# Expert tiles with the transpose a turn ahead, eight result slots, scatters in one piece, prefills on another queue

### What is the reference?

```python
x = L0_attn_x                                   # (4, 512, 128) f32
x = x + 0.5 * _L0_ffn_ref(_layernorm(x), ...)   # attention, then a mixture of experts
x = x + _L0_attn_ref(_layernorm(x), ...)        # causal attention
x = x + 0.5 * _L0_ffn_ref(_layernorm(x), ...)
x = x + 0.5 * _L1_ffn_ref(_layernorm(x), ...)   # dense, two low-rank adapted experts
x = x + _L1_attn_ref(_layernorm(x), ...)        # causal attention
x = x + 0.5 * _L1_ffn_ref(_layernorm(x), ...)

def _L0_ffn_ref(x, ...):
    ...
    x = x + (o @ wo + bo)                       # 16 heads of 8, not causal
    hn2 = _layernorm(x, ln2_g, ln2_b).reshape(-1, h)
    idx = jnp.argmax(hn2 @ gate_w + gate_b, axis=-1)
    mid = jax.nn.relu(jnp.einsum('th,ehf->etf', hn2, w1) + b1[:, None, :])   # 8 experts, 128 -> 512
    y = jnp.einsum('etf,efh->eth', mid, w2) + b2[:, None, :]                 # 512 -> 128
    moe = y[idx, jnp.arange(hn2.shape[0])]
    return x + moe.reshape(b, s, h)
```

### What does the change do?

The transpose of a tile stands one turn earlier in the plan. The expert's number is read into VectorE's register after the copy of the tile before. The four prefills move from SyncE's queue, all at quad 4.0, to ScalarE's, at quads 4.0, 5.0, 6.0 and 7.0. `ysb` has eight slots in place of four and lies in `pt`, where `yall` now has two parts of half its size. The placing is three events in place of one, and the scatters, the norms' steps and the routing have other places in the plan.

```diff
-NY = 4
+NY = 8
-BESIDE = [("lstats", 0.35), ("lrstd", 0.35), ("xfold", 0.45), ("lnorm", 0.7), ("lT", 0.9), ("gate", 1.1)]
-ALONE = [("lstats", 0.15), ("lrstd", 0.15), ("xfold", 0.2), ("lnorm", 0.5), ("lT", 0.65), ("gate", 0.85)]
-
-ROUTE_BESIDE = [("pick", 1.2), ("rank", 1.35), ("place", 1.4)], 1.8, 0.2
-ROUTE_ALONE = [("pick", 0.9), ("rank", 1.15), ("place", 1.2)], 1.6, 0.16
+BESIDE = [("lstats", 0.35), ("lrstd", 0.35), ("xfold", 0.55), ("lnorm", 0.8), ("lT", 1.3), ("gate", 1.7)]
+ALONE = [("lstats", 0.15), ("lrstd", 0.15), ("xfold", 0.25), ("lnorm", 0.55), ("lT", 0.8), ("gate", 1.05)]
+
+ROUTE_BESIDE = [("pick", 2.0), ("rank", 2.5), ("place", 2.7), ("place", 2.9), ("place", 3.1)], 3.2, 0.15
+ROUTE_ALONE = [("pick", 1.1), ("rank", 1.4), ("place", 1.45), ("place", 1.65), ("place", 1.85)], 1.7, 0.005
...
-        jobs += [(up - (0.35 if t < 2 else 2 * TILE - 0.03), "lay", hm, t), (up - (0.3 if t == 0 else 0.05), "tt", hm, t),
+        jobs += [(up - (0.35 if t < 2 else 2 * TILE - 0.03), "lay", hm, t), (up - TILE - 0.05, "tt", hm, t),
                  (up, "up", hm, t), (up + TILE + 0.02, "dn", hm, t), (up + TILE + 0.07, "ysend", hm, t)]
...
-... (4.0, "pads", 0, None), ...
+... *[(4.0 + hm, "pads", hm, None) for hm in range(4)], ...
...
-        yall = ptf[:, YALL_AT:YALL_AT + 2 * TILES * P].rearrange("p (a c) -> p a c", c=P)
+        yall = [ptf[:, at:at + TILES * P].rearrange("p (a c) -> p a c", c=P) for at in (YALL_AT, XS_AT)]
+        ysb = ptf[:, YSB_AT:YSB_AT + NY * P].rearrange("p (a c) -> p a c", c=P)
...
-        ysb = sb("ysb", [P, NY, P])
...
+                elif name == "pads":                      # in ScalarE's program
+                    need(a, const_done, NCONST)
+                    a.dma_start(d["sorted"][n].rearrange("(t p) c -> p t c", p=P), sorted_rows[0])\
+                        .then_inc(prefilled, 16)
...
+            def expert_of(eng, hm, t):
+
+                k_ = SLOTS * (hm % 2) + t
+                return eng.value_load(owner[0:1, k_:k_ + 1], min_val=0, max_val=E - 1)
...
                 elif name == "lay":
-                    v.wait_ge(owner_step, 3 * n + 3)
...
-                    k_ = SLOTS * (n % 2) + at
-                    e = v.value_load(owner[0:1, k_:k_ + 1], min_val=0, max_val=E - 1)
-                    v.tensor_copy(we[:, number_of(n, at) % NWE, :], experts[:, bass.ds(e, 1), :]
+                    v.tensor_copy(we[:, number_of(n, at) % NWE, :], experts[:, bass.ds(next_expert[n], 1), :]
                                   .rearrange("p o c -> p (o c)")).then_inc(laid, 1)
+                    if at + 1 < SLOTS:
+                        next_expert[n] = expert_of(v, n, at + 1)
...
-                elif name == "pads":                      # in SyncE's program
-                    need(sp, const_done, NCONST)
-                    for hm in range(4):
-                        sp.dma_start(d["sorted"][hm].rearrange("(t p) c -> p t c", p=P), sorted_rows[0])                            .then_inc(prefilled, 16)
```

More of the change, by code:

```diff
@@ L120, in routing @@
     steps, scatter, every = how
-    return [(at + after, name, hm, None) for name, after in steps] + \
+    return [(at + after, name, hm, i - 2 if name == "place" else None) for i, (name, after) in enumerate(steps)] + \
         [(at + scatter + every * j, "scatter", hm, j) for j in range(TILES)]
@@ L209, in schedule @@
               for i in range(loads)]
-    first += [(-0.9, "wflip", 0, None), (2.9, "gates", 0, None), (4.0, "pads", 0, None), (8.0, "late", 0, None), (8.6, "late", 1, None)]
+    first += [(-0.9, "wflip", 0, None), (2.9, "gates", 0, None), *[(4.0 + hm, "pads", hm, None) for hm in range(4)], (8.0, "late", 0, None), (8.6, "late", 1, None)]
     first += [(14.2 + 0.15 * f, "flip", f, None) for f in range(FLIPS)] + [(15.2, "perm", 0, None)]
@@ L346, in program @@
         YALL_AT = XS_AT + SLOTS * ROW
+        YSB_AT = YALL_AT + TILES * P
         sorted_rows = [stage[:, 0:SLOTS * ROW].rearrange("p (a c) -> p a c", c=ROW),
                        ptf[:, XS_AT:YALL_AT].rearrange("p (a c) -> p a c", c=ROW)]
-        yall = ptf[:, YALL_AT:YALL_AT + 2 * TILES * P].rearrange("p (a c) -> p a c", c=P)
+        yall = [ptf[:, at:at + TILES * P].rearrange("p (a c) -> p a c", c=P) for at in (YALL_AT, XS_AT)]
+        ysb = ptf[:, YSB_AT:YSB_AT + NY * P].rearrange("p (a c) -> p a c", c=P)
         mid_e = stage[:, 4 * S:6 * S].rearrange("p (a b c) -> p a b c", a=2, c=P)
         hTm = sb("hTm", [P, 2, P])
-        ysb = sb("ysb", [P, NY, P])
         relu = stage[:, 0:2 * S].rearrange("p (a c) -> p a c", a=2)
@@ L876, in over_e @@
                 return t[:, :].rearrange("p (i o) -> p i o", o=1).broadcast_to([P, TILES, E])
+            def expert_of(eng, hm, t):
+                k_ = SLOTS * (hm % 2) + t
+                return eng.value_load(owner[0:1, k_:k_ + 1], min_val=0, max_val=E - 1)
+            next_expert = {}
             for ev in plan:
@@ L991, in dve_program @@
                     for j in range(TB):
-                        v.bn_stats(l_stats[:, j, :], res[:, n % NRES, j, 0:P] if n < 8 else tile(x, n % NB, j))                            .then_inc(ln_stat, 1)
+                        v.bn_stats(l_stats[:, j, :], res[:, n % NRES, j, 0:P] if n < 8 else tile(x, n % NB, j))\
+                            .then_inc(ln_stat, 1)
                     v.wait_ge(ln_stat, 8 * n + 4)
@@ L1029, in dve_program @@
                                   pair_of(ka)[:, 0, 0:(TILES + 1) * E]).then_inc(a_free, 1)
-                elif name == "place":
-                    v.wait_ge(picked, n + 1)
+                elif name == "place" and at == 0:
                     v.wait_ge(a_free, at_a[("rank", n, None)] + 1)
@@ L1040, in dve_program @@
                     step(v.tensor_reduce(first[:, :], more[:, :, 0:E], AX, ALU.add))
+                elif name == "place" and at == 1:
+                    v.wait_ge(picked, n + 1)
                     step(v.scalar_tensor_tensor(score[:, :, :], first[:, :].rearrange("p (o e) -> p o e", o=1)
@@ L1049, in dve_program @@
                     v.tensor_copy(pos[:, n % 2, :], posf[:, :]).then_inc(placed, 1)
+                elif name == "place":
+                    need(v, placed, n + 1)
                     step(v.tensor_tensor(last_e[:, :], first[:, :], ntile[:, :], ALU.add))
@@ L1058, in dve_program @@
                     v.tensor_copy(owner[:, SLOTS * (n % 2):SLOTS * (n % 2 + 1)], ownerf[:, :]).then_inc(owner_step, 1)
-                    need(v, placed, n + 1)
+                    v.wait_ge(owner_step, 3 * n + 3)
+                    next_expert[n] = expert_of(v, n, 0)
                 elif name == "lay":
-                    v.wait_ge(owner_step, 3 * n + 3)
                     need(v, w_rest, 16 * len(rest))
@@ L1079, in dve_program @@
                     need(v, x_folded, n + 1)
-                    v.scalar_tensor_tensor(tiles(x, n % NB), tiles(yall, n % NB), 0.5, tiles(x, n % NB), ALU.mult,
+                    v.scalar_tensor_tensor(tiles(x, n % NB), tiles(yall[n // 2 % 2], n % 2), 0.5, tiles(x, n % NB), ALU.mult,
                                            ALU.add).then_inc(x_moe, 1)
@@ L1290, in sync_program @@
                         sp.dma_start(dst, src, allow_slow_non_contiguous=True).then_inc(gates_loaded, 16)
-                elif name == "pads":
-                    need(sp, const_done, NCONST)
-                    for hm in range(4):
-                        sp.dma_start(d["sorted"][hm].rearrange("(t p) c -> p t c", p=P), sorted_rows[0])                            .then_inc(prefilled, 16)
                 elif name == "late":
                     if n == 0:
-                        sp.dma_start(idx[:, :], d["L1_ffn_top_k_indices"].rearrange("(o k) -> o k", o=1))                            .then_inc(idx_loaded, 16)
+                        sp.dma_start(idx[:, :], d["L1_ffn_top_k_indices"].rearrange("(o k) -> o k", o=1))\
+                            .then_inc(idx_loaded, 16)
                         sp.wait_ge(prefilled, 16 * 4)
@@ L1325, in sync_program @@
                         need(sp, y_sent[r], 16 * len(range(r, (hm + 1) * SLOTS, NY)))
-                    sp.dma_start(tiles(yall, b), d["y_rows"][hm][(b % 2) * S:(b % 2 + 1) * S, :]
+                    sp.dma_start(tiles(yall[hm % 2], b % 2), d["y_rows"][hm][(b % 2) * S:(b % 2 + 1) * S, :]
                                  .rearrange("(t p) c -> p t c", p=P)).then_inc(y_loaded[b], 16)
```

### What does the profiler show before the change?

How to read it: one execution, slowest core, us unless ns; L and a number is a source line. 1 busy time by engine, 2 the same in 40 slices (tenths; PEclk the granted TensorE clock), 3 DMA queues, 4 the chain that set the end, 5 groups by cost and what they waited for, 6 DMA issues and landing times.

```text
span 1141.0 us, 25462 instructions
## 1 busy us (share of the span) xinstructions
PE 941.0 (82%) x10040; PEld 495.8 (43%) x10040; DVE 790.1 (69%) x1424; ACT 678.7 (59%) x1471; POOL 332.6 (29%) x603
## 2 busy tenths in 40 slices
PE   2699698997757699999998989877577779989997
PEld 1123233234646455554323333266564455555454
DVE  4789498853534677878998989444345578888645
ACT  2288586766425377777798867854252227766731
POOL 3543211421434322323233215235231122211100
PEclk9699898989979999999999999998698899999999
DMA  6118341001022221221120100101200212110000
GB/s 189 38 39 143 69 129 31 21 2 40 32 76 72 60 55 38 59 54 35 31 53 25 40 1 21 37 13 36 67 22 26 56 27 62 46 44 4 4 20 18
DMA packets 75384, 52.29 MB, mean 46 GB/s; under 512 B 16546, under 2 KB 72642, under 8 KB 75266
## 3 DMA queue, kind: packets, MB, share of 16 engines
q1 hardware_dynamic: 71444, 43.84, 15.6%
q0 software_dynamic: 2944, 6.05, 1.6%
q10 hardware_dynamic: 878, 0.79, 0.3%
HBM read 13.64 MB, written 11.06 MB: 22 GB/s over the span
## 4 chain that ended last, share of the span: by engine, by line
PE 50%; DVE 17%; issue 14%; ACT 13%; SPq 3%; DMA 2%; POOL 1%; DVEq 0%; another core or an unknown queue 0%; POOLq 0%; ACTq 0%
PE ps L587 13%; PE ps L661 12%; ACT pt L797 7%; DVE negm L957 5%; PE ps L711 5%; PE ps L725 3%; DVE blockm L948 3%; PE ps L617 3%; PE ps L731 2%; PE ps L593 2%; PE ps L717 2%; ACT stage L832 2%; ACT hTm L825 1%; PE ps L621 1%; SPq L1294 1%
## 5 line engine op out<-in xcount | busy, mean ns | idle before, releaser
L797 ACT ACTIVATE pt<-ps 128x512 f32<-128x512 f32 (+1 forms) x896 | 457.5, 566 | 175.7 <-PE ps L587 128.8
L957 DVE TENSOR_REDUCE negm<-ps 128x2 f32<-128x1024 f32 x256 | 301.8, 1219 | 44.4 <-PE ps L587 41.5
L661 PE MATMUL ps<-pt,va 128*32 128x256 f32 (+1 forms) x4352 | 279.4, 346 | 13.1 <-ACT ot L803 5.2
L948 DVE TENSOR_REDUCE blockm<-ps 128x8 f32<-128x1024 f32 (+1 forms) x192 | 195.5, 1042 | 42.4 <-PE ps L587 28.3
L587 PE MATMUL ps<-ks,qs 61*128 61x128 bf16 (+2 forms) x1536 | 174.4, 294 | 38.4 <-DVE negm L957 15.4
L587 PE MATMUL ps<-qs,ks 64*128 64x128 bf16 (+3 forms) x1408 | 170.6, 299 | 19.2 <-DMA qs<-mrow 9.7
L661 PEld LDWEIGHTS ps<-pt,va 128*32 128x32 f32 x4352 | 92.7, 109 | 127.8 <-issue 82.0
L587 PEld LDWEIGHTS ps<-ks,qs 61*128 61x128 bf16 x1536 | 54.6, 95 | 194.3 <-issue 93.7
L832 ACT ACTIVATE stage<-ps,pt 128x128 f32<-128x128 f32 x240 | 68.6, 368 | 85.1 <-PE ps L711 75.6
L711 PE MATMUL ps<-hTm,pt 128*128 128x128 f32 x480 | 76.6, 308 | 45.4 <-ACT hTm L825 35.1
L1235 POOL CAST mpart<-negm 128x16 bf16<-128x16 f32 x64 | 13.0, 204 | 289.5 <-DVE negm L957 127.2
(11 more groups left out here) (167 smaller groups left out, 1052.3 us busy)
## 6 DMA issues: line engine op xcount, KB each, us to landing
qs<-parts SPq DMA_DIRECT2D x80, 128.0 KB
ks<-parts SPq DMA_DIRECT2D x75, 128.0 KB
experts<-in_L_ffn_w SPq DMA_DIRECT2D x16, 256.0 KB
sorted<-stage SPq DMA_DIRECT2D x4, 967.5 KB, 15.1
qs<-mrow SPq DMA_DIRECT2D x128, 6.0 KB
pt<-y_rows SPq DMA_DIRECT2D x8, 256.0 KB, 4.2
qs<-parts SPq DMA_DIRECT2D x32, 56.0 KB
ks<-parts SPq DMA_DIRECT2D x30, 56.0 KB
```

Source lines behind the costliest of these rows:

```text
L661: ins = pe.matmul(pv_bank[32 * j:32 * j + 32, q0:q1], va[n % 2][:, kb, value_at(g, j):value_at(g, j) + 32], pt[:, k_, from_:from_ + q1 - q ...
L797: a.activation(pt[:, k_ % NPT, S * s:S * s + width], b_bank(o + s)[:, 0:width], ACT.Exp).then_inc(b_free, 1)
L948: v.tensor_reduce(blockm[:, g % 2, :, t, PLACES[c_]], pair_of(ka)[:, :, 0:width].rearrange("p s (b c) -> p s b c", c=P), AX, ALU.max, nega ...
L957: v.tensor_reduce(negm[:, g % 2, :, t, c_], pair_of(ka), AX, ALU.max, negate=True).then_inc(a_free, 1)
```

### How long did it take before?

| | before |
|---|---|
| median of 3 runs | 1136.4 us |
| profiled execution, time / span | 1143.07 / 1141.0 us |
| PE busy | 941.0 us (82%) |
| DVE busy | 790.1 us (69%) |
| ACT busy | 678.7 us (59%) |
| POOL busy | 332.6 us (29%) |
| mean granted TensorE clock | 0.934 |
| expert tiles hm 0 and 1 on VectorE, from the first lay to the last result | 269.8 to 384.5 us |

### What was expected?

TensorE was taken to pace the expert-tile turns, its up products waiting for hTm. Savings of 26 + 8 + 9 + 3 + 4 = 50 us gave 1086 us, between 1062 and 1112.

### Faster or slower?

Change in run time: -6.8%.

The changed kernel takes 1057.7 us (median of 4 runs, 1056.7 to 1061.31) against 1136.8 us before (4 runs). The ratio is 0.9323, with a 95% interval of 0.9289 to 0.9357: 79 us less, where 50 were forecast.

The account below looks back on a forecast made before the run.

Parts of the forecast that it names:

- The norms and the routing: Across the kernel: later norms and split placing remove short in-order waits, perhaps 3 us.
- The order of the turn: Two expert-tile stretches: transpose a turn ahead lets other products fill the wait for hTm; 26 of 31.9 us removed.
- The sorted rows earlier: Second half of each expert stretch: scatters in one piece, issued some five turns earlier, save 8 of 12.7 us.
- The prefills: Where prefills hold up the row of maxima: one per quad leaves room for that transfer; 9 of TensorE's 9.7 us.
- The clock: TensorE's granted clock: fewer holes should keep it up, for another 4 us.
- The way to a slower kernel: Four prefills cost 9.7 us each, VectorE's weight copies pace turns, half of 32 us returns: 1149 us; slower given 0.04.

### Why was the prediction wrong: the places of the norms and the routing?

50 us were forecast; the gain is 79 us by the medians and 77 us by the ratio of 0.9323. It has three causes, found by undoing each in the changed kernel. All that acts on a turn of an expert tile (its transpose, up and down products) is worth 33 us: with it undone the kernel took 0.9615 of the time of before, against 0.9323. The later places of the norms and the routing are worth 29 us (0.9581). The prefills sent one by one are worth 9 us (0.9402). These make 71 of the 77 us; the other 6 are within the uncertainty of about 7 us of each figure. No kernel undid two of the three together, so that they simply add is not shown, and which of the first two is the larger can't be said.

- **The norms and the routing (the step that failed).** They were put at 3 us, as short in-order waits; they brought 29. Over the whole trace of before, TensorE waited 25.8 us, 13 times, for transposes of the norm that stood in its queue ahead of their input (13.5 us for `hTa`, 12.3 for `res`), and after the change 2.4. Putting back the norms' places alone brought back 27.1 us of such waits and cost 18 us. The forecast was read from three stretches of the trace. Even these hold 12 us of the waits, one of 5.7 us among them, four times what was put in the sum, and the other 13.8 us lay outside. The rest of the 29, 12 us (with ±8), is the routing. At the one place looked at, its placing in one piece, with a wait and a step of the attention behind it, kept VectorE from the maxima for 4.9 us, and TensorE's granted clock there was 0.78 in place of 1.00; that this is what all of the 12 us come from is not shown. With 29 in place of 3 the same sum gives 1060 us, below the range's lower end of 1062: this one step, 26 us too small, is nearly the whole miss.
- **The order of the turn (the mechanism was right, near in size partly by luck).** The transpose a turn ahead was to remove 26 us of waiting for hTm, the transposed rows that ScalarE takes out for the up product; the order undone alone costs 22.5 us, and 31 with the expert's number read inside the copy's step again, which the prediction had not priced. An undisturbed turn fell by more than the wait in it, from 2.74 to 1.89 us, by 0.85, of which the wait is 0.58 us. Another 0.17 us is the transpose itself: it lasts 0.27 us, and with no wait behind it the up product starts 0.10 us after it. The last 0.10 us lies between the starts of up and down (1.00 against 0.90). For 60 turns that would be 51 us. They did not all gain that much, since VectorE, the boundary between two halves and other work pace many of them. So two errors of opposite sign met here.
- **The sorted rows earlier (wrong).** This was put at 8 us. With four slots and spread scatters put back, TensorE waits 8.7 us for the rows of the second half of the second stretch again, and the kernel is not slower (0.9285 against 0.9323). In the profiles that half is 5.4 us longer without the early rows, and the half before it 3.7 us shorter without the burst of scatters (42.5 against 46.2 us), so that the two may cancel; in the first stretch neither shows, and some 3 us of any difference of profiles is scatter.
- **The prefills (right).** The forecast was 9 us for TensorE's wait of 9.7 us; with all four on SyncE's queue again the wait is 12.4 us, the granted clock from 115 to 130 us is 0.59 instead of 1.00, and 9 us are lost. SyncE's issues of the four took 14.5 us, and the transfer of the maxima stood behind them. Whether the other queue or the spacing is what counts was not separated. The Trainium skill, DMA: Bandwidth & Descriptors, section "Issuing engines are not separate DMA queues", says that transfers from several engines run on the same 16 DMA engines and interleave. The trace of the changed kernel agrees: from 100 to 104 us 1622 packets of ScalarE's queue (q10) and 159 of SyncE's (q1) began.
- **The clock (right in direction).** The mean granted clock rose from 0.934 to 0.952 in the profiles. It was put at 4 us, which can't be separated. The rise goes with the norms and the routing: with their places put back the four runs had 0.933 to 0.942, against 0.952 to 0.956 with the change whole, while with the order of the turn put back they had 0.948 to 0.967. So what the clock brought seems to lie for the most part within the 29 us above.
- **The way to a slower kernel (did not come).** Four prefills were to cost 9.7 us each; the longest wait for the maxima's transfer after is 1.4 us. VectorE's weight copies were to pace the turns. In undisturbed turns they do not, as VectorE itself waits 0.64 us for TensorE there; with the number read inside the copy's step it does pace, at about 2.1 us a turn. In disturbed turns they do hold TensorE up: its waits for weight copies rose from 4.7 to 15.0 us.

### What carries over to other kernels?

Where all engines walk one plan in order, list the waits of the whole trace by the instruction that waits, and not only in the stretches that the diff names: thirteen waits, most of 1 to 3 us, for one kind of instruction standing ahead of its input were worth 18 us here, near the 22.5 us of the order of the main loop's turn. Price a turn by its period, from start to start, and not by the wait row in it. And undo a gain that seems plain by itself: a burst that serves the next stage early can take its time from the one that runs.

### What did the runs show of the hardware that was not expected?

VectorE stood still for 9.6 us ahead of a tiny copy of the changed kernel's first expert stretch, put down by the profile to an unknown queue (its timeline; the step before it had ended at 284.43 us):

```profile
294.00 0.15 DVE L1089 COPY numbers_y<-stage 128x1 uint32<-128x1 uint32 x1 [9.56 <-remote]
```

The down product that VectorE takes out there had ended on TensorE more than 8 us earlier, at 285.71 us:

```profile
284.58 1.13 PE L718 MATMUL ps<-pt,stage 128*128 128x128 f32 x8 [0.79 <-ACT stage L833]
```

In the same 10 us ScalarE had two such waits, of 3.9 and 4.6 us. They began while GpSimd issued the burst of eight scatters (276.8 to 287.1 us) or right behind it; with the scatters spread out and four slots VectorE still had three waits for an unknown queue, of 12.2 us in all over the trace, against three of 15.0 us, and in the kernel before two, of 7.2 us. What they waited for stays open, and no experiment took it apart.
